# Features kept by channel in memory, the second layer's features finished on chip in quarters, and the first layer's turned on chip

**Profile.** One profiled execution on the slowest core, in us unless ns is written; L12 is line 12 of the kernel. 1 busy time (PEld: TensorE's weight loads), 2 busy tenths in 40 slices (PEclk: granted clock), 3 DMA queues, 4 the chain that ended last, 5 costly groups with the idle time before them and its releaser, 6 DMA issues. The chain is left out here.

```text
span 1473.0 us, 112189 instructions
## 1 busy us (share of the span) xinstructions
PE 1132.8 (77%) x50971; PEld 821.6 (56%) x50971; DVE 1022.2 (69%) x2494; ACT 715.7 (49%) x1407; POOL 744.7 (51%) x615
## 2 busy tenths in 40 slices
PE   3400598999999999189699999999999961142998
PEld 3300235677777776143588888888888850031443
DVE  7999687999999999576466665656656653463341
ACT  5610134666666666033576776767767740011330
POOL 4020016999999998021577777677777720000120
PEclk9755699999999999589799999999999985555999
DMA  7410662222232222364455555555555524402001
GB/s 223 142 29 4 139 121 55 71 73 71 73 76 73 73 68 49 66 163 118 101 138 141 143 136 146 136 143 144 136 145 136 136 50 151 107 4 57 1 0 29
DMA packets 101890, 142.33 MB, mean 97 GB/s; under 512 B 20124, under 2 KB 89368, under 8 KB 101784
## 3 DMA queue, kind: packets, MB, share of 16 engines
q1 hardware_dynamic: 91320, 118.08, 32.4%
q10 hardware_dynamic: 7936, 12.02, 3.8%
q0 software_dynamic: 2528, 11.01, 2.3%
HBM read 46.85 MB, written 7.41 MB: 37 GB/s over the span
## 5 line engine op out<-in xcount | busy, mean ns | idle before, releaser
L1026 POOL TENSOR_TENSOR probs<-exps,point_inv 128x480 f32<-128x480 f32 x352 | 358.6, 1039 | 178.2 <-DVE point_inv L1277 140.6
L971 POOL TENSOR_TENSOR vectors<-sorted_rows,centre 128x960 f16<-128x960 f32 x170 | 322.0, 1894 | 0.3
L1050 ACT ACTIVATE mapped<-ps_mapped 128x512 f32<-128x512 f32 x352 | 206.7, 595 | 87.9 <-PE ps_mapped L1163 86.8
L1195 PE MATMUL outs<-probsT,mapped 128*32 128x30 f32 x16896 | 229.6, 198 | 11.8 <-issue 10.7
L1057 ACT ACTIVATE probsT<-ps_probsT 128x512 f32<-128x512 f32 x352 | 189.9, 590 | 64.6 <-PE ps_probsT L1173 63.9
L1195 PEld LDWEIGHTS outs<-probsT,mapped 128*32 128x32 f32 x16896 | 198.3, 110 | 37.5 <-issue 28.9
L1173 PE MATMUL ps_probsT<-ident,probs 128*128 128x128 f32 x1408 | 192.2, 280 | 27.7 <-issue 24.5
L1264 DVE TENSOR_REDUCE row_max<-scores 128x32 f32<-128x320 f32 x176 | 84.9, 482 | 182.2 <-PE scores L1141 181.9
L1141 PE MATMUL scores<-by_head,apart_points 128*30 128x40 f16 x16896 | 189.4, 186 | 9.8 <-issue 6.2
L1141 PEld LDWEIGHTS scores<-by_head,apart_points 128*30 128x30 f16 x16896 | 165.2, 92 | 37.9 <-issue 14.0
L1173 PEld LDWEIGHTS ps_probsT<-ident,probs 128*128 128x128 f32 x1408 | 153.6, 143 | 40.7 <-issue 32.1
(11 more groups left out here) (288 smaller groups left out, 1374.5 us busy)
## 6 DMA issues: line engine op xcount, KB each, us to landing
by_head<-vectors SPq DMA_DIRECT2D x704, 60.0 KB, 5.1
twice<-vectors SPq DMA_DIRECT2D x258, 120.0 KB
ordered<-orders_scratch SPq DMA_DIRECT2D x32, 512.0 KB, 9.0
twice<-vectors ACTq DMA_DIRECT2D x94, 120.0 KB, 2.3
centre<-feats_scratch SPq DMA_DIRECT2D x128, 64.0 KB
mixed<-feats_scratch SPq DMA_DIRECT2D x4, 1024.0 KB, 8.9
sorted_rows<-in_L_ffn_down_wq POOLq DMA_DIRECT2D x4, 896.0 KB, 4.8
sorted_rows<-in_L_ffn_gate_wq POOLq DMA_DIRECT2D x4, 768.0 KB, 6.0
```

Source lines behind the costliest of these rows:

```text
L971: ins = eng.tensor_tensor(vectors[:, n % VSLOTS].rearrange("p (s c j) -> p s c j", s=STRIPS, j=WIN), unit_rows(sorted_rows, n), unit_centr ...
L1026: gp.tensor_tensor(probs[:, n % 2, groups, 0:BLK].rearrange("p b (q j) -> p b q j", q=TRI), exps[:, n % 2, groups].unsqueeze(2).broadcast_ ...
L1050: sc.activation(mapped[:, n % 2, k * PER_MAP:(k + 1) * PER_MAP, :], ps_mapped[k % 2][:].rearrange("p (b o) -> p b o", o=O), ACT.Copy).then ...
L1195: ins = mm(outs[slot][go * O + oh * C:go * O + (oh + 1) * C, gh * DATA + e * BLK:gh * DATA + (e + 1) * BLK], mapped[:, slot, strip * SUBS ...
```

**Timings so far.**

| | before |
|---|---|
| median of three | 1473.49 us |
| profiled execution, its time / its span | 1474.81 us / 1473.0 us |
| PE / DVE / ACT / POOL busy | 1132.8 / 1022.2 / 715.7 / 744.7 us |
| mean granted clock | 0.884 |
| first window attention ends, second gather's first product | 595 us, 633.9 us |
| second window attention ends, first staged query | 1208.5 us, 1288.4 us |
| first transposition of the feed-forward | 1347.8 us |

**Computes.**

```python
# x [16,32,512]; coords = ctx_4096, of which three channels are used; ln = layernorm over the last axis
def xattn(coords, feats, ...):
    inds_list = [window of 10 neighbours in each of 4 space-filling orders]
    g1 = graph_features(f0, inds_list, perm1, W_lin1, b_lin1)  # gather, attention of 10x10 per point and head, linear
    h1 = lrelu(instance_norm(einsum('oc,bnkc->bonk', W_conv1, g1), (2, 3)))
    feats1 = h1.max(axis=-1)                                   # [B, 32, N]
    g2 = graph_features(feats1.T, inds_list, perm2, W_lin2, b_lin2)
    h2 = lrelu(instance_norm(einsum('oc,bnkc->bonk', W_conv2, g2), (2, 3)))
    feats2 = h2.max(axis=-1)                                   # [B, 64, N]
    h3 = einsum('oc,bcn->bon', W_conv3, concat([feats, feats1, feats2], axis=1))
    return lrelu(instance_norm(h3, (2,)))

def attn(x):                       # for each of the 512 positions, over the 16 batches, 32 channels
    q = transpose(x, (2, 0, 1))
    prob = softmax(einsum('lnc,lmc->lnm', q, q) / sqrt(c))
    return x + transpose(einsum('lnm,lmc->lnc', prob, q), (1, 2, 0))

x = x + xattn(ctx_4096, ln(x), ...)
x = x + attn(ln(x))
x = x + ffn(ln(x), ...)            # silu(gate) * up, down, with dequantised weights
```

**Change tried.** The scratch of the features goes from [batch, channel, point] to [channel, batch, point], so a head's centre channels for both batches of a pair are one load of 4 KB rows in place of two of 2 KB rows. The close of layer 0 bends (leaky relu) pair by pair, turns the result by the tensor engine and splits it into the three parts for the next gather, while it is stored. The scaling of the weights in the gather goes from ahead of the first batch to between batches. Close of layer 1, mixing and batch attention become one block on quarters of the points by channels, whose statistics are joined over the four quarters through the tensor engine. The feed-forward starts from the quarters. The strip statistics of the second layer are aggregated pair by pair in the window attention.

```diff
+        early = 2 if layer == 1 else 0
+        def orders_of(b):
+            return g["first_orders"][:, b] if b < early else ordered[:, b % ORDERS]
...
+            for b in range(early, B):
+                if b - ORDERS >= early:
                     sp.wait_ge(hot_ready, 4 * (b - ORDERS + 1))
...
+                load_orders(sp, g, ordered[:, b % ORDERS], b, order_in[b % ORDERS])
                 if b == ORDERS:
...
+            for b in range(B):
                 make_hot(b)
+                if b == 2:
+                    find_top()
+                if b == 4:
+                    spread_top()
+                if b == 6:
+                    scale_weights()
...
+                if b == 2:
+                    pe.wait_ge(w_top_ready, 1)
+                    nc.tensor.transpose(scale[0:1, 0:P], w_top[:], g["ident"][:]).then_inc(top_turned, 1)
+                if b == 4:
+                    pe.wait_ge(top_ready, 1)
+                    nc.tensor.matmul(scale[:, P:P + 1], ones_row, top[:], start=True, stop=True).then_inc(top_spread, 1)
...
+def load_centre(engine, g, layer, tile, pair, h, loaded):
     feats = g["feats"]
...
+    src = bass.AP(feats.tensor, feats.offset + (layer * C + 8 * h) * (B * N) + 2 * pair * N,
+                  [[0, METHODS], [B * N, 8], [1, 2 * N]])
+    engine.dma_start(tile[32 * h:32 * h + 32, 0:2 * N], src).then_inc(loaded, 16)
...
+                if layer == 1 and u == UNITS - 1 and pair + 1 < PAIRS:
+                    dve.wait_ge(closed, n + 3)
+                    for gh in range(GH):
+                        vec.bn_aggr(strip_stats[:, pair, gh, :], hstats[:, pair, gh].rearrange("p u s -> p (u s)"))
...
+            for t in range(RT):
+                for r in range(2):
+                    pe.wait_ge(relu_ready, 2 * t + r + 1)
+                    for k in range(2):
+                        ins = nc.tensor.transpose(turned[:, t, k, r, :], hmax[:, 2 * t + r, 0, k * P:(k + 1) * P], g["ident"][:])
+                ins.then_inc(turned_ready, 1)
...
+            for t in range(RT + 1):
+                if t < RT:
+                    act.wait_ge(turned_ready, t + 1)
+                    for half in range(2):
+                        nc.scalar.activation(part_half(part_of(by_point, 0, t), half), turned_half(t, half), ACT.Copy)\
+                            .then_inc(high_ready, 1)
+                if t >= 1:
+                    act.wait_ge(left_ready, 2 * t)
+                    nc.scalar.activation(part_of(by_point, 1, t - 1), rest[:, t - 1], ACT.Copy).then_inc(middle_ready, 1)
...
+            def bend(pair):
+                dve.wait_ge(normed_ready, pair + 1)
+                vec.scalar_tensor_tensor(hmax[:, pair], hmax[:, pair], 0.2, hmax[:, pair], ALU.mult, ALU.max)\
+                    .then_inc(relu_ready, 1)
+            def take_left(t):
+                dve.wait_ge(high_ready, 2 * t + 2)
+                for half in range(2):
+                    vec.tensor_tensor(part_half(rest[:, t], half), turned_half(t, half),
+                                      part_half(part_of(by_point, 0, t), half), ALU.subtract).then_inc(left_ready, 1)
             for pair in range(PAIRS):
...
+                vec.tensor_scalar(hmax[:, pair, 0], hmax[:, pair, 0], shift[:, pair, 0:1], rstd[:, pair, 0:1],
+                                  ALU.subtract, ALU.mult).then_inc(normed_ready, 1)
+                if pair >= 1:
+                    bend(pair - 1)
+                if pair >= 4 and pair % 2 == 0:
+                    take_left(pair // 2 - 2)
+            bend(PAIRS - 1)
+            for t in range(2, RT):
+                take_left(t)
         @block.sync
         def _(sp):
...
+            for b in range(2):
+                load_orders(sp, g, g["first_orders"][:, b], b, orders_in)
+            by_pair = g["feats"].rearrange("c (t e) n -> e c t n", e=2)
+            for pairs in (slice(0, PAIRS // 2), slice(PAIRS // 2, PAIRS)):
+                sp.wait_ge(relu_ready, pairs.stop)
+                for strip in range(STRIPS):
+                    batch, half = strip // 2, strip % 2
+                    sp.dma_start(by_pair[batch][C:C + O, pairs, half * STRIP:(half + 1) * STRIP],
+                                 hmax[strip * O:(strip + 1) * O, pairs, 0, :]).then_inc(stored, 16)
+            sp.wait_ge(orders_in, 32)
+            sp.wait_ge(stored, 32 * STRIPS)
...
             pe.wait_ge(w_ready, 1)
...
+            for t in range(FOUR):
+                pe.wait_ge(first_in[t], 32)
+                for k in range(4):
+                    rows, at = slice(k // 2 * 64, k // 2 * 64 + 64), k % 2 * QL
+                    mm(products[k * C:(k + 1) * C, t, :], w_first[rows], first[rows, 4 * t:4 * t + 4, at:at + QL],
+                       start=True, stop=False, skip_group_check=True)
+            for t in range(FOUR):
+                pe.wait_ge(relu_ready, 2 * t + 2)
+                for k in range(4):
+                    rows, at = slice(k // 2 * 64, k // 2 * 64 + 64), k % 2 * QL
+                    ins = mm(products[k * C:(k + 1) * C, t, :], w_last[rows], hmax[rows, 2 * t:2 * t + 2, :, at:at + QL],
+                             start=False, stop=True, skip_group_check=True)
                 ins.then_inc(products_ready, 1)
...
+                if i >= 2:
+                    pe.wait_ge(said_ready, GROUPS * (i - 1))
+                for quarter in range(4):
+                    mm(banks[:, quarter, 0:ITS * 32], g["ident"][:], g["apart"][:], start=True, stop=False,
+                       skip_group_check=True)
...
+            def take_stats(tile, t):
+                for b in range(4 * t, 4 * t + 4):
+                    ins = vec.bn_stats(parts[:, b, :], tile[:, b, :])
+                link(ins)
+                for b in range(4 * t, 4 * t + 4):
+                    ins = vec.bn_aggr(quarter_stats[:, b, :], parts[:, b, :])
+                return ins
+            def join_quarters(time, after):
+                after.then_inc(q_aggregated, 1)
+                dve.wait_ge(q_mean_done, time + 1)
+                link(vec.tensor_copy(q_mean[:], sums[:, 2 + 2 * time]))
+                link(vec.tensor_tensor(q_work[:, 0], quarter_stats[:, :, 0], q_mean[:], ALU.subtract))
+                link(vec.tensor_tensor(q_work[:, 0], q_work[:, 0], q_work[:, 0], ALU.mult))
+                vec.tensor_tensor(quarter_stats[:, :, 1], quarter_stats[:, :, 1], q_work[:, 0], ALU.add).then_inc(q_spread, 1)
+                dve.wait_ge(q_var_done, time + 1)
+                q_newton.on_vector(dve, link, sums[:, 3 + 2 * time], q_rstd[:], eps_ready, 2 + time)
+            mixed = products[:].rearrange("p t (b l) -> p (t b) l", b=4)
+            for t in range(FOUR):
+                dve.wait_ge(products_ready, t + 1)
+                ins = take_stats(mixed, t)
+            join_quarters(0, ins)
+            for t in range(FOUR):
+                for b in range(4 * t, 4 * t + 4):
+                    ins = vec.tensor_scalar(x1[:, b, :], mixed[:, b, :], q_mean[:, b:b + 1], q_rstd[:, b:b + 1],
+                                            ALU.subtract, ALU.mult)
+                ins.then_inc(fused_ready, 1)
+            dve.wait_ge(x_in, 64)
+            for t in range(FOUR):
+                dve.wait_ge(fused_ready, t + 1)
+                link(vec.scalar_tensor_tensor(of_four(x1, t), of_four(x1, t), 0.2, of_four(x1, t), ALU.mult, ALU.max))
+                link(vec.tensor_tensor(of_four(x1, t), of_four(x_rows, t), of_four(x1, t), ALU.add))
+                ins = take_stats(x1, t)
+            join_quarters(1, ins)
+            for b in range(B):
+                ins = vec.tensor_scalar(queries[:, b, :], x1[:, b, :], q_mean[:, b:b + 1], q_rstd[:, b:b + 1],
+                                        ALU.subtract, ALU.mult)
+            ins.then_inc(queries_ready, 1)
             flat = "p q r c -> p (q r) c"
...
+            def take_top(i):
                 dve.wait_ge(scored, i + 1)
...
+                if i >= 1:
+                    dve.wait_ge(weighed, i)
+                masked = banks[:, :, 0:ITS * 32].rearrange("p q (r c) -> p q r c", c=32)
+                link(vec.tensor_reduce(row_max[:].rearrange("p (q r) -> p q r", q=4), masked, AX_X, ALU.max))
+                vec.tensor_tensor(logits[:], masked,
+                                  row_max[:].rearrange("p (q r) -> p q r", q=4).unsqueeze(3).broadcast_to([P, 4, ITS, 32]),
+                                  ALU.subtract).then_inc(scores_read, 1)
+            def take_said(i):
+                dve.wait_ge(weighed, i + 1)
+                for group in range(GROUPS):
+                    there, here = (bass.AP(tile.tensor, tile.offset + (i * SPAN + group * PAIR),
+                                           [tile.ap[0], [8, ITS], [1, PAIR], [QL, B]]) for tile in (x2, base))
+                    vec.tensor_tensor(there, banks[:, group, 256:256 + ITS * 32]
+                                      .rearrange("p (r l b) -> p r l b", r=ITS, l=PAIR), here, ALU.add)\
```

(54 more changed lines are left out.)

538 lines of the change are left out of this document (227 added, 311 removed).

**Predicted.** The prediction took three stretches with a nearly idle tensor engine as bound by a serial chain of vector work and memory trips. Savings of 42 (end) + 13 (between layers) - 4 (scaling) + 1 (centre loads) = 52 us gave 1421 us, range 1406 to 1436.

**After the run.** Run time went down by 2.9%.

The kernel after takes 1430.44 us (median of four runs, 1427.92 to 1432.99). The kernel before, run beside it, takes 1474.23 us (1470.64 to 1475.97). The ratio is 0.9706, with a 95% interval of 0.9677 to 0.9736: 43.8 us less. The profiled executions have spans of 1473.0 and 1426.0 us, 47.0 us apart, and a mean granted clock of 0.884 and 0.904. The profiled execution of the kernel after was the fastest of its four (1427.92 us), so its stages add up to 2.5 us less than the median.

A forecast was written before the change was run, and what follows sets the result against it.

The forecast's parts named there:

- the queries' trip: Before the first staged query: the query's store and reload leave, 14.2 us in which the vector engine waits for the queries.
- The end, up to the first staged query: From the end of the second window attention to the first staged query: 50 us instead of 79.1, 29 less.
- the features' trip: After the second window attention: the features' store and reload leave, 18 us from the store's issue to the first mixing product.
- aggregations: Before the first staged query: fourteen of sixteen aggregations (5.1 us together) leave, 4.5 us of it.
- the work in quarters and its joins: Before the first staged query: statistics and normalisations in 16 pieces of 128, two joins at some 3 us more each.
- The batch attention: Batch attention up to the message's store: loses the vector masking pass, gains mask products; 34 us instead of 37.5, 3.5 less.
- The message's trip and the start of the feed-forward: From the message's store to the feed-forward's first transposition: no trip or adding pass, a third join; 12 us instead of 21.9.
- Between the layers: From first-layer store to third gather batch, 34.2 us before: reload work overlaps the store, two orders load early; 13 us less.
- the scaling of the weights among the batches: In both gathers: the scaling of the weights moves into the loop, about 2 us more each.
- The larger centre loads: Centre loads of the window attentions: larger loads free the queue a little, 0 to 4 us, taken as 1 less.
- The feared loss of 0.7 us in each of 176 units through the shared room: Window attention stalled by the shared room for products; with a doubled remaining tail chain, about 1540 us; slower 0.02.

**Why the prediction was right about the gain, and where it missed.**

The forecast was 1421 us, range 1406 to 1436, with a chance of 0.96 for faster. Measured were 1430.4 us against 1474.2: a ratio of 0.9706, in the range, and 9 us above the forecast. The profiled spans are 47.0 us apart where 52 were forecast.

**The main cause.** The gain is time that a serial chain spent waiting for tensors to go to memory and come back between two stages, unchanged. Put back one at a time into the new kernel, the queries' trip cost 14.2 us, the second layer's features' trip 25.4 us (waited for as a whole), and the reload, turning and splitting between the layers, with the orders loaded no earlier than before, 13.6 us (12.4, 22.2 and 11.8 us if each is set against the old kernel of its own round). These don't add up to the gain of 43.8 us, as the new layout also brought new work and new waits. In the trace of the new kernel the vector engine's 14.2 us wait for the queries and its 26.9 us of waits for the mixing's products (20.0 for the first, 6.8 for the later ones) are gone. The fourth trip, the attention's message, was not put back by itself; in the trace the 14.6 us wait for it is gone, and its stretch is 12.5 us shorter. The engines do not work less: the tensor engine is busy for 1132.8 and 1133.5 us, the vector engine for 1022.2 and 1030.5.

**The end, up to the first staged query** (forecast 50 us in place of 79.1). It took 52.8, 2.7 us more, and that it came so near is luck in part, as its terms missed by more and cancelled. The forecast took off 18 us for the features' trip, 14.2 for the queries' and 4.5 for aggregations, and by its total left 7.7 for the work in quarters and its joins. The features' trip was worth more: with it the vector engine waited 26.9 us, 6.8 of them between the statistics of the later tiles. The work in quarters cost more: from the first mixing statistic to the queries it is 32.3 us, where whole rows took 25.5 with these 6.8 us of waits in them, so 13.7 more. And the aggregations brought nothing: most of them left (5.13 to 0.76 us), but the vector engine then sits idle for 5.79 us, since the product that joins the means stands on the tensor engine behind the turning of mixing weights whose load is only issued when the block begins.

**The batch attention** (forecast 34 us in place of 37.5, "3.5 less"). This is the step that failed. It took 44.0, 6.5 more. The forecast weighed a masking pass of the vector engine against mask products of the tensor engine, and both as work. The work came out near it: without the waits for "issue" (time in which an engine stands still and no semaphore ends it) the stretch is, roughly, 35.4 us in the new kernel and 36.3 in the old one. What was not in the sum is that the tensor engine ran out of instructions. Its scorings and weighings are runs of 128 tiny products with a weight load each, at some 13 ns a pair, and the mask products put 8 more pairs ahead of each scoring. In the new trace it waits 8.6 us for "issue", ended by no other engine and no load, in pieces of up to 2.6 us that break the weighings at product 102 to 116 of 128, on the critical chain; in the old one it was 1.2 us. With the mask put back on the vector engine the stretch took 38.0 us, with 2.9 us of such waits, and the whole kernel 1424.2 us. With 26 idle pairs of load and product put ahead of that same kernel's attention, which change none of its work and only move it in the stream, the stretch took 47.0 us with 13.4 us of such waits, and the kernel 1434.6 us. A scoring that broke after 18 products broke after 120 then, 26 less and 128 further on. So it isn't the mask products' work, but the place at which the instruction stream's refills fall: late in a weighing, at product 102 to 119, a refill cost 2.0 to 2.6 us, and early, at product 6 to 49, 0.3 to 1.2. Where the places fell was not designed, so the size of this loss is in part chance. The new kernel with its mask products kept and its places moved was not run, nor the old one with a shift. The granted clock is no rival: it was 0.50 of full speed, the 1.2 GHz level, in this stretch of all four kernels.

The Trainium skill, in "Runtime: NRT & Kernel Launch", section "Instruction fetch mechanics", says that an engine's instruction memory is refilled in blocks of 16 KiB, 256 instructions, the next one fetched while the current one runs, and that the cost of crossing a boundary is mostly hidden. The trace agrees on the block: three instruction transfers carry 0.05 MB, and the breaks lie 127 or 128 pairs of load and product apart. It does not agree that the cost is hidden here: the refills showed as waits of up to 2.6 us each.

**The message's trip and the start of the feed-forward** (forecast 12 us in place of 21.9). It took 9.4: the feed-forward starts from what lies on chip, and the store runs beside it. The term was right in kind, and the saving forecast was 2.5 us too small.

**Between the layers** (forecast 13 less, and 2 more for the scaling of the weights among the batches). The stretch from the first closing to the next window attention went from 105.1 to 94.4 us, 10.7 less, where the sum has 11. The third batch started 15.7 us earlier, counted from the closing. Then 5.0 us were given back, where the forecast has 2: the orders, which need some 9 us to land, held up the vector engine by 4.25 us and the tensor engine by 2.2, and the scaling stopped the tensor engine for another 2.1 us. Again two errors of some 3 us cancelled. In the first gather the forecast has 2 us more; the trace has 2.0, but this part of the span varied between 232.9 and 236.6 us over kernels that share its code, so it confirms nothing.

**The larger centre loads** (forecast 1 less). The second window attention fell from 508.5 to 501.8 us. With the loads alone put back into eight pieces it took 509.7, while it took 500.6 to 503.4 in five other variants with four pieces. So this term was worth 5 to 9 us there by the traces, and it was mis-sized. The time is not queue time freed, as the forecast has it: the tensor engine waits as long as before (31.6 and 33.0 us) and is busy for less (476.9 and 468.8 us) with the same products. In the whole time it can't be told: the variant with eight pieces took 1433.0 us, and its ratio to the old kernel is that of the new one (0.970 and 0.9706). The first window attention did not move (363.0 in both); its tensor engine is busy for 3 us less there too, but the vector engine is busy for 348 of the 363 us, which may be what sets the length. The feared loss of 0.7 us in each of 176 units through the shared room did not come.

Added up, the new kernel is slower than forecast by 2.7 us ahead of the batch attention and by 10.0 in it, and faster by 2.5 behind it and by 5.7 in the window attention; the rest is 1.0 us. That makes 5.5 us, which is why the profiled spans differ by 47.0 us and not by 52 (52.5 before rounding). The rest of the 9 us by which the median missed lies in the executions that were profiled: the new kernel's was 2.5 us under its median, and the old one's 1.3 us above the 1473.5 us that the forecast started from.

**What to carry to other kernels.**

Where two stages hand on a tensor through memory and the chain between them is serial, price the hand-over from the trace as store landing plus load landing (13.7 us for a megabyte here, 23.5 for two), and ask whether the next stage can work in the layout that the last one left, even if its own work grows by a few microseconds for that. Before moving a small pass from the vector engine to an idle tensor engine, look whether the stream there is already made of long runs of tiny products: waits put down to "issue" in the middle of such a run, with instruction transfers a little ahead of their ends, mean that the supply of instructions is the price, and not the work. In a stage with such runs, compare variants with some idle products ahead of it too, since such a shift alone moved the stretch by 9 us here. And follow a reload's waits to their end: here 6.8 us of them came after its first tile.

**What the runs showed of the hardware that was not expected.**

- The tensor engine's runs of 32x32 products stop for 0.3 to 2.6 us at certain places of the instruction stream, for 2.0 to 2.6 where the place is late in a weighing. Moving the stream by 26 pairs of load and product took the batch attention from 38.0 to 47.0 us with the same work. In the new kernel 102 products take 1.34 us, 13 ns for each with its load; the 128 pairs from one break to the next are then 1.7 us of work, and a run resumes some 2.4 us after its transfer. The second window attention has such waits as well, in pieces of up to 2.3 us before the change and 2.8 after it.
- A weight scaling of 128x192 elements on the vector engine took 1.38 us, where the kernel before has 0.31, and it ended when a GpSimd operation that had begun before it ended (647.70 and 647.58 us). In the first gather it was 1.32 against 0.26 us, again under such an operation. The Trainium skill, in "SBUF — State Buffer", section "SBUF: two separate sides", says that the vector engine, for some of its operations only, and GpSimd share a pair of ports that is locked for a whole instruction and not divided. Both places in the trace agree for this operation, which lasted until the other was through. Not every vector operation was held: three on 128x1 elements that began under each of the two GpSimd operations took their usual 0.15 to 0.21 us.
- Four loads of 4 KB rows in place of eight of 2 KB rows, with the same bytes, shortened the second window attention by 5 to 9 of 509 us and the first by nothing. In both the tensor engine was busy for less with the same products (468.8 us for 476.9, and 336.9 for 340.1), and in the second its waits were no shorter. The first may be held to its length by the vector engine, which is busy for 96% of it and for 62% of the second; no run tests that. Why the products take longer beside the smaller pieces stays open.
